# Graph attention on one core: edge masks by two comparisons of 512 columns, and the clamp of the exponents on ScalarE

### Which function is being tuned?

```python
Wh_src, Wh_dst = Wh[src], Wh[dst]
attn = (jnp.concatenate([Wh_src, Wh_dst], axis=-1) * a[None]).sum(-1)
attn = jax.nn.leaky_relu(attn, negative_slope=0.2)
attn = attn + edge_feat @ W_e.T
max_v = jax.ops.segment_max(attn, dst, num_segments=N)
max_v = jnp.maximum(max_v, -1000000000.0)
exp_v = jnp.exp(attn - max_v[dst])
denom = jax.ops.segment_sum(exp_v, dst, num_segments=N)
alpha = exp_v / (denom[dst] + 1e-09)
agg = jax.ops.segment_sum(alpha[..., None] * Wh_src, dst, num_segments=N)
```

### Which lines change?

The mask is 1 where edge and node do not meet and 0 where they do, written by one tensor_tensor for four tiles, with `rel` repeated along the columns. The factor -2^100 moves into `ident4`, and ScalarE's conversions take scale -1. VectorE writes `e1` with its sign turned; the clamp is a Relu on ScalarE, and the exponential has scale -1.

```diff
-                a.activation(hotT[:, r].rearrange("p t e -> p (t e)"), phT[:], ACT.Copy, scale=1.0 / BIG, bias=1.0)\
+                a.activation(hotT[:, r].rearrange("p t e -> p (t e)"), phT[:], ACT.Copy, scale=-1.0, bias=1.0)\
...
-                a.activation(hot[:], far[:, r], ACT.Copy, scale=1.0 / BIG, bias=1.0).then_inc(ev["hot_"].sem, 1)
+                a.activation(hot[:], far[:, r], ACT.Copy, scale=-1.0, bias=1.0).then_inc(ev["hot_"].sem, 1)
...
                     if old:
                         i, r, v = old
+                        ev["e1_"].wait(act, v)
+                        ev["ex"].wait(act, v - 1)
+                        a.activation(e2[:], e1[:], ACT.Relu).then_inc(ev["e2_"].sem, 1)
                         ev["e2_"].wait(act, v)
                         ev["pagg_"].wait(act, v - 2)
-                        a.activation(msg[:, q, :, D:DW], e2[:].rearrange("p (t h) -> p t h", h=H), ACT.Exp).then_inc(ev["ex"].sem, 1)
+                        a.activation(msg[:, q, :, D:DW], e2[:].rearrange("p (t h) -> p t h", h=H), ACT.Exp, scale=-1.0)\
+                            .then_inc(ev["ex"].sem, 1)
...
-                c(v_.tensor_copy(ident4[:], identf[:].unsqueeze(1).to_broadcast([P, H, P])))
+                c(v_.tensor_scalar(ident4[:], identf[:].unsqueeze(1).to_broadcast([P, H, P]), -BIG, None, ALU.mult))
...
                     def fars(t0, t1):
                         if now:
                             i, r, v = now
-                            for t in range(t0, t1):
-                                ins = v_.tensor_scalar(far[:, r, t, :], iotab[:], rel[:, r % 2, t:t + 1], -BIG, ALU.not_equal, ALU.mult)
+                            ins = v_.tensor_tensor(far[:, r, t0:t1], iotab[:].unsqueeze(1).to_broadcast([P, t1 - t0, P]),
+                                                   rel[:, r % 2, t0:t1].unsqueeze(2).to_broadcast([P, t1 - t0, P]), ALU.not_equal)
...
                         ev["ms_"].wait(dve, v)
-                        v_.tensor_tensor(e1[:], attn[:, r], ms[:], ALU.subtract).then_inc(ev["e1_"].sem, 1)
+                        ev["e2_"].wait(dve, v - 1)
+                        v_.tensor_tensor(e1[:], ms[:], attn[:, r], ALU.subtract).then_inc(ev["e1_"].sem, 1)
...
-                    if old:
-                        ev["e1_"].wait(dve, v)
-                        ev["ex"].wait(dve, v - 1)
-                        v_.tensor_single_scalar(e2[:], e1[:], 0.0, ALU.min).then_inc(ev["e2_"].sem, 1)
```

More of the change, by code:

```diff
@@ L968, in _ @@
                 a = nc.scalar
-                owns(act, "weighed wsd_ sdn_ hot_ hotT_ partsT_ wm_ sc ex aggden mput")
+                owns(act, "e2_ weighed wsd_ sdn_ hot_ hotT_ partsT_ wm_ sc ex aggden mput")
                 act.wait_ge(setup, 1)
@@ L1051, in _ @@
                 v_ = nc.vector
-                owns(dve, "rel_ far_ zs_ z_ z2_ attn_ hi_ r1_ mid_ lo_ zred cmax_ mnew dm_ mhi_ mr1_ mmid_ mlo_ ms_ e1_ e2_ "
+                owns(dve, "rel_ far_ zs_ z_ z2_ attn_ hi_ r1_ mid_ lo_ zred cmax_ mnew dm_ mhi_ mr1_ mmid_ mlo_ ms_ e1_ "
                           "msg_ num1 num2 den1 den2")
```

### What does the profiler show before the change?

One profiled execution on the slowest core, in us unless ns is written; L12 is line 12 of the kernel. 1 busy time (PEld: TensorE's weight loads), 2 busy tenths in 40 slices (PEclk: granted clock), 3 DMA queues, 4 the chain that ended last, 5 costly groups with the idle time before them and its releaser, 6 DMA issues. The chain is left out here.

```text
span 9717.8 us, 147376 instructions
## 1 busy us (share of the span) xinstructions
PE 5268.0 (54%) x37721; PEld 4671.2 (48%) x38033; DVE 5689.1 (59%) x17391; ACT 2464.3 (25%) x7923; POOL 6412.7 (66%) x6773
## 2 busy tenths in 40 slices
PE   5677777777613333333333777777774333333334
PEld 4555555555512333333333777777773333333333
DVE  7899999999873222222236888888885222222223
ACT  2466666666540000000013333333332000000001
POOL 1566666666506777777753777777772777777774
PEclk7899999999955555555656888888886555555556
DMA  5222222222222222222223222222223222222223
GB/s 166 78 48 49 49 49 49 49 49 49 43 68 58 53 53 53 53 53 53 53 62 85 59 60 59 59 59 60 59 59 97 53 53 53 53 53 53 53 53 104
DMA packets 485150, 587.44 MB, mean 60 GB/s; under 512 B 234979, under 2 KB 363559, under 8 KB 485069
## 3 DMA queue, kind: packets, MB, share of 16 engines
q0 software_dynamic: 227104, 500.09, 20.2%
q1 hardware_dynamic: 257742, 86.41, 3.5%
q10 hardware_dynamic: 224, 0.10, 0.0%
HBM read 520.64 MB, written 65.45 MB: 60 GB/s over the span
## 5 line engine op out<-in xcount | busy, mean ns | idle before, releaser
L466 POOL DMA_INDIRECT s_rows<-table,s_slots x3328 | 3159.5, 949 | 1112.1 <-issue 1005.1
L1308 PE MATMUL s_pagg<-s_hot,s_rows 128*128 128x128 f32 x6656 | 1545.7, 426 | 2703.7 <-DMA s_rows<-table,s_slots 2703.7
L1308 PEld LDWEIGHTS s_pagg<-s_hot,s_rows 128*128 128x128 f32 x6656 | 1439.5, 328 | 2809.9 <-issue 2809.9
L466 POOL DMA_INDIRECT a_rows<-table,a_slots x1664 | 1580.1, 950 | 775.6 <-issue 475.8
L466 POOL DMA_INDIRECT p_rows<-table,p_slots x1664 | 1580.5, 950 | 556.3 <-issue 506.5
L1292 DVE TENSOR_TENSOR sums<-sums,s_pagg 128x128 f32 x416 | 120.2, 289 | 2804.1 <-PE s_pagg L1308 2804.1
L1477 PE MATMUL p_pagg<-p_hot,p_prod 128*128 128x128 f32 (+1 forms) x9984 | 1452.9, 318 | 546.7 <-issue 488.2
L1477 PEld LDWEIGHTS p_pagg<-p_hot,p_prod 128*128 128x128 f32 (+1 forms) x9984 | 1418.1, 221 | 581.7 <-issue 581.7
L1077 DVE TENSOR_REDUCE a_tmax<-a_pz 128x4 f32<-128x512 f32 x1664 | 1138.7, 689 | 14.6 <-PE a_pz L887 5.6
L887 PE MATMUL a_pz<-a_partsT,a_pick 96*128 96x128 bf16 x6656 | 690.7, 229 | 160.2 <-DVE a_tmax L1077 108.5
L884 PE MATMUL a_pz<-a_ident,a_far 128*128 128x512 bf16 x1353 | 549.7, 406 | 221.5 <-DVE a_tmax L1077 128.5
(11 more groups left out here) (270 smaller groups left out, 7684.4 us busy)
## 6 DMA issues: line engine op xcount, KB each, us to landing
s_rows<-table,s_slots POOLq DMA_INDIRECT x3328
a_rows<-table,a_slots POOLq DMA_INDIRECT x1664
p_rows<-table,p_slots POOLq DMA_INDIRECT x1664
x<-n_xout SPq DMA_DIRECT2D x42, 448.0 KB
table<-n_hout SPq DMA_DIRECT2D x42, 448.0 KB
t_eft<-in_ef POOLq DMA_DIRECT2D x14, 960.0 KB
shx<-t_fac SPq DMA_DIRECT2D x14, 960.0 KB, 3.9
p_fac<-shx SPq DMA_DIRECT2D x208, 64.0 KB
```

The lines of the kernel that those rows point to most:

```text
L466: g.indirect_dma_start(rows[:, r, t, 0:width], None, table, bass.IndirectOffsetOnAxis(slots[:, r * G + t:r * G + t + 1], 0)).then_inc(land ...
L1308: ins = pe.matmul(pagg[:, q, 0:P], rows[:, r, t, :], hot[:, q, t, :], start=(t == 0), stop=(t == G - 1))
```

### What were the times without the change?

| what | value |
|---|---|
| time, median of 3 | 9728.78 us |
| the profiled execution | 9719.44 us, span 9717.8 us |
| VectorE busy, whole span | 5689.1 us (59%) |
| L1077, maxima from PSUM, whole span | x1664, 1138.7 us, mean 689 ns |
| L1158, the clamp, from 1000 to 2600 us | x143, 31.3 us, mean 219 ns |
| L1099, first of VectorE's turn, from 1000 to 2600 us | idle before it 75.2 us |
| L466, gathers of the attention on GpSimd, whole span | x1664, 1580.1 us, mean 950 ns |

### Faster or slower?

The kernel needs nearly the same time, 0.29% less.

The changed kernel takes 9701.75 us (median of 8 runs, 9690.67 to 9704.71), beside 9729.67 us of the kernel before (8 runs, 9722.61 to 9737.66). The ratio is 0.9971, with a 95% interval from 0.9962 to 0.9981: 28 us less, 0.3%. The profiled execution has a span of 9689.1 us, 28.7 us less than before; both profiled executions took about 10 us less than the median of their kernel, so the difference between the traces stands for that between the medians.

The account below looks back on a forecast made before the run. The prediction took VectorE as the limit, at 11.1 us a turn. Masks (0.17 us) and clamp (0.08 us) together save 0.25 us a turn, times 208 turns 52 us or 0.5%, giving 9677 us, range 9632 to 9722.

Parts of the forecast that it names:

- the masks' term: VectorE's masks: two comparisons of 512 columns at 1.37 us replace eight small ones at 1.54, 0.17 us a turn less.
- what would come back: Attention turn: no term for returning idle time; the 0.25 us a turn was counted in full over 208 turns.
- VectorE as the limit: Steady part of the attention: VectorE is busy for 1492.94 of 1600 us and sets the turn of 11.1 us.
- GpSimd had room: GpSimd's gathers in the attention: 10.0 us a turn needed, which leaves about 1 us of room.
- 686 ns were estimated for 512 columns: One new mask comparison on VectorE: 686 ns, taking mixed bfloat16 and float32 operands to run at the float32 pace.
- the slow comparison of 0.9 us: Mask comparison with repeated per-edge value: 0.9 us instead of 0.69, about 9766 us in all; chance of slower 0.07.
- the term could be a little larger: Masks on VectorE: four old comparisons hold it 0.72 us from start to start, so the saving could be a little more.
- The clamp gives back 0.08 us: The minimum on 32 columns leaves VectorE: 0.08 us a turn, from its start to the next operation's start.
- ScalarE had the room: ScalarE in the attention: 6.8 us of work a turn; the added clamp, about 0.2 us, lies off the path.

Follow-up runs that it names:

- repetition: The changed kernel with 24 empty instructions on VectorE ahead of its loop, run once, the loop's instructions the same: 9693.52 us beside 9719.94, ratio 0.9972.

### Why the forecast of 9677 us had the right direction and was 25 us too low

The forecast was 52 us less, and 28 us less was measured; 9701.75 us lies within its range of 9632 to 9722 us. **The main cause of the gain is VectorE's own time in a turn: the change shortened its operations by 0.206 us a turn, 0.076 us of that came back as idle time, and 0.130 us x 208 turns are 27 of the 28 us.** Two steps of the forecast failed: the masks' term was too large by 0.05 us a turn (10 us in all), and what would come back was put at nothing (16 us in all).

**VectorE as the limit: right.** Without the second mask comparison of a turn (half of the edges left out), an operation that held VectorE for 0.599 us, the turn fell by 0.664 us and the kernel took 9558.79 us beside 9693.52 us of the changed kernel in a repetition. Nothing close behind VectorE held the turn. GpSimd had room, as the forecast said: it stood idle for VectorE for 178 us of 1600 before the change and 106 us after it.

**The masks give back 0.17 us a turn: too much, 0.121 measured.** The width was priced rightly: 686 ns were estimated for 512 columns and 686 ns measured, with one operand in bfloat16 and the other in float32; the slow comparison of 0.9 us, which the forecast named as the way to a loss, did not come. What failed is the unit. The sum took busy times, 1.54 us against 1.37, and busy time counts the stretch in which the next operation has already started. From start to start the eight small comparisons held VectorE for 1.330 us and the two large ones for 1.209. By that unit the term is 25 us instead of 35. The forecast added that the term could be a little larger, as four of the old comparisons held the engine for 0.72 us in one place. That reading pointed the wrong way: twice 0.72 is 1.44 us, less than 1.54, and a start-to-start time must not be set against a busy time. With the masks alone changed, the kernel took 9708.61 us beside 9719.94.

The Trainium skill, page "VectorE: DVE Perf Modes", section "The perf-mode tier table", has `tensor_tensor` at one column per cycle in float32 and at two with bfloat16 in SBUF; its section "The TRN2 errata" gives (N + 151) / 0.96 ns for the float32 form, 691 ns for 512 columns. The 686 ns of the mixed form here agree with the slower rate. Its section "Rules for kernel authors" says to keep the number of operations small. The trace agrees: the two comparisons of 512 columns hold VectorE for 1.209 us, the eight of 128 for 1.330, about 0.17 us each.

**The clamp gives back 0.08 us: right in size.** The clamp held VectorE for 0.089 us from start to start, and the stretch in which it stood fell by 0.085 us. With the clamp alone moved the kernel took 9706.64 us beside 9719.94, where 0.08 x 208 would be 17 us; its trace has the turn 0.035 us shorter, as 0.031 us of idle time ahead of the maxima came back there too. ScalarE had the room: its added operation took 212 ns and no engine waited for it for a time that shows.

**Nothing comes back: wrong, 0.076 us a turn did, 16 us in all.** The forecast had no term for it. It is idle time in two places.

0.045 us stand ahead of the eight maxima of a turn (0.063 us before, 0.108 after), where VectorE mostly waits for TensorE; 0.030 of them stand ahead of the last one (0.024 us before, 0.053 after). This time arises in stretches in which TensorE's granted clock falls to its lower level, 1.2 GHz: the part of it within 1 us of such a stretch rose from 0.032 to 0.076 us a turn, the rest stayed at 0.031 to 0.032. The busy times around such a stretch, kernel after:

```profile
core 0: us, PE busy (x) PEld busy (x) DVE busy (x) ACT busy (x) POOL busy (x), PEclk, DMA share, GB/s
...
1942.00:1945.00 3.00, 2.29 (x30) 1.60 (x31) 3.00 (x10) 1.48 (x3) 2.30 (x3) 0.85 0.22 51
1945.00:1948.00 3.00, 2.67 (x20) 2.24 (x20) 2.56 (x7) 2.91 (x14) 2.39 (x3) 0.58 0.29 63
1948.00:1951.00 3.00, 2.26 (x19) 1.89 (x18) 2.61 (x13) 0.88 (x5) 0.59 (x2) 1.00 0.10 23
```

and its timeline:

```profile
1942.82 0.39 PE L887 MATMUL a_pz<-a_partsT,a_pick 96*128 96x128 bf16 x4
...
1945.74 0.63 PE L887 MATMUL a_pz<-a_partsT,a_pick 96*128 96x128 bf16 x4
...
1946.90 0.63 PE L887 MATMUL a_pz<-a_partsT,a_pick 96*128 96x128 bf16 x4 [0.33 <-issue]
...
1947.02 0.18 DVE L1172 TENSOR_TENSOR a_attn<-a_z,efw 128x32 f32<-128x32 f32 x1
...
1947.57 0.69 DVE L1081 TENSOR_REDUCE a_tmax<-a_pz 128x4 f32<-128x512 f32 x1 [0.37 <-PE a_pz L887]
```

Four matmuls take 0.63 us instead of 0.39, and VectorE, which waits at this step only near such stretches, stands idle for 0.37 us. There are fewer such stretches after the change (44 between 520 and 2560 us, 54 before), but they fall more often where VectorE feels them: it idled over 0.15 us at this step in 29 of 184 turns, and in 12 before. The stretches all start 3.8 to 6.3 us behind the start of a turn. Of those that start 4.75 to 5.75 us behind it, in the seven traces together, 110 of 165 came with such a wait, of the others 22 of 127; 14 of the 54 stretches lay there before the change and 31 of the 44 after it. The idle time at this step is in the kernel with the masks alone too (0.051 us a turn), hardly in the one with the clamp alone (0.027), and it went away with half of the masks (0.005), where only 12 such stretches are left in the loop. So it isn't a wall that a shorter turn runs into. Why the stretches fall where they do stays open.

0.030 us stand at the end of the turn: VectorE idles 0.525 us at the second of every four turns, after 0.407. This goes with the place of the code in VectorE's loop of four turns. It was there with loops of 244 and 248 instructions and not with 252, 272 and 276, and with one counting instruction put into the changed kernel's turn (248 to 252 in the loop) it fell back to 0.406 us, while the kernel took 9690.34 us. In the four traces in which it can be read, a delay of 0.10 to 0.13 us stands ahead of the 118th or 119th instruction of the loop, whatever that instruction is, and it costs time only where it falls into the end of a turn. No run shows by which rule the place decides.

Together these are 0.075 of the 0.076 us.

### What carries over to other kernels?

Where an engine runs its operations back to back, price a change by start-to-start times in the timeline, not by busy time or by the mean of one: the operations overlap at their ends, and many small ones overlap more in sum than a few large ones. To learn whether an engine is the limit all the way, leave one of its operations out and see whether the turn falls by its start-to-start time. And expect a few hundredths of a microsecond per turn to come back through waits that have nothing to do with the work that was removed, such as a delay at one place of the loop's code, or stretches of lower TensorE clock that fall elsewhere in the turn.

### What did the runs show of the hardware that was not expected?

The gathers of GpSimd, whose code is the same, became longer with the masks of 512 columns: 984 ns in the mean instead of 950. 150 of 1664 took more than 1.1 us, up to 1.5, where 2 did before; 147 did with the masks alone, 9 with the clamp alone, and 200 in the repetition of the changed kernel. The timeline has one under a comparison (kernel after):

```profile
2015.53 0.69 DVE L1087 TENSOR_TENSOR a_far<-a_iotab,a_rel 128x512 bf16<-128x512 bf16 x1
...
2015.80 1.25 POOL L466 DMA_INDIRECT a_rows<-table,a_slots  x1 [1.10 <-DVE a_msg L1191]
...
2017.35 0.94 POOL L466 DMA_INDIRECT a_rows<-table,a_slots  x1 [0.30 <-issue]
```

Of the 150, 125 ran at some time beside a comparison, and the other 25 beside VectorE's weighing of 384 columns. The weighing does it without the new masks too: before the change, gathers that met it alone took 988 ns in the mean and up to 1212, those that met the small comparisons alone 951. A gather that met neither took at most 976 ns, before and after. No cost of it shows here, as GpSimd still waited for VectorE (106 us of 1600). The Trainium skill, page "VectorE: DVE Perf Modes", section "Two Vector instructions with no wait between them", says that an instruction with two SBUF inputs reads the second through an interface that it shares with GpSimd. The large comparison and the weighing both have two inputs in SBUF, so the longer gathers would fit that, but the runs don't show by which way the two meet.

The end of a turn on VectorE costs 0.29 to 0.53 us of idle time within the loop, and 1.00 us where the loop goes back to its head, in every kernel that ran: 0.52 to 0.55 us a turn in the mean, more than twice what the whole change took away. Most of it is a load of registers (0.53 us). VectorE's sequencer starts it about when the last weighing starts, within 0.05 us in the turns without a delay, but 0.48 us behind that where the loop goes back.
